# Long self attention in a decoder kernel: inverse softmax sums copied over rows by DMA, and three rotating pairs of banks

**Profile.** How to read it: one execution, slowest core, us unless ns; L and a number is a source line. 1 busy time by engine, 2 the same in 40 slices (tenths; PEclk the granted TensorE clock), 3 DMA queues, 4 the chain that set the end, 5 groups by cost and what they waited for, 6 DMA issues and landing times.

```text
span 2131.0 us, 27189 instructions
## 1 busy us (share of the span) xinstructions
PE 1814.4 (85%) x10505; PEld 1033.6 (49%) x10505; DVE 1087.0 (51%) x2162; ACT 850.8 (40%) x1406; POOL 516.0 (24%) x574
## 2 busy tenths in 40 slices
PE   4598898877997988979888988798988978979888
PEld 3354654633354555543445564434554643455546
DVE  5576476553654553346455534562645255636442
ACT  2222222213643453336343533463534425625342
POOL 2476276200350021005300300071003001700120
PEclk7799899987998989989999898899998988989899
DMA  7000000000000000000000000000000000000000
GB/s 199 1 1 0 0 0 0 0 0 0 1 1 0 1 1 1 6 0 1 1 1 1 1 1 6 0 1 1 1 1 1 1 6 0 1 1 1 1 1 6
DMA packets 18260, 13.27 MB, mean 6 GB/s; under 512 B 7643, under 2 KB 14783, under 8 KB 18143
## 3 DMA queue, kind: packets, MB, share of 16 engines
q1 hardware_dynamic: 17951, 11.65, 1.9%
q10 hardware_dynamic: 192, 0.02, 0.0%
HBM read 10.55 MB, written 1.05 MB: 5 GB/s over the span
## 4 chain that ended last, share of the span: by engine, by line
PE 66%; issue 10%; DVE 7%; ACT 6%; POOL 5%; POOLq 5%; DVEq 1%; DMA 0%; SPq 0%; ACTq 0%
PE PSUM L1255 6%; PE PSUM L1432 5%; PE PSUM L1424 5%; PE PSUM L422 4%; PE PSUM L1332 4%; PE PSUM L1303 4%; PE PSUM L378 3%; PE PSUM L1319 2%; POOLq L863 2%; PE PSUM L1397 2%; POOLq L861 2%; POOL OTA L865 2%; POOL OTA L860 2%; PE PSUM L400 2%; PE PSUM L1315 2%
## 5 line engine op out<-in xcount | busy, mean ns | idle before, releaser
L577 DVE TENSOR_REDUCE negmax<-PSUM 128x2 f32<-128x1024 f32 (+3 forms) x256 | 256.5, 1016 | 138.6 <-PE PSUM L384 81.8
L233 POOL TENSOR_TENSOR rstd<-var,neg_half 128x4 f32<-128x4 f32 (+1 forms) x33 | 33.5, 1015 | 973.9 <-DVE var L223 888.5
L559 ACT ACTIVATE PTA<-PSUM 128x1024 f32<-128x1024 f32 (+1 forms) x224 | 214.3, 963 | 107.3 <-PE PSUM L422 106.3
L1255 PE MATMUL PSUM<-PTA,VA 128*64 128x512 f32 x512 | 146.5, 650 | 4.7 <-ACT OTA L538 2.2
L1687 ACT ACTIVATE PTA<-PSUM,V 128x512 f32<-128x512 f32 x128 | 88.0, 687 | 136.1 <-PE PSUM L1424 133.1
L639 POOL TENSOR_TENSOR QXA<-QXA,PTA 128x1024 f32<-128x1024 f32 x56 | 132.7, 2370 | 35.2 <-ACT PTA L559 31.8
L422 PE MATMUL PSUM<-QSTACK,KSTACK 64*128 64x512 f32 (+3 forms) x512 | 116.0, 473 | 22.3 <-ACT PTA L559 9.0
L2019 DVE TENSOR_REDUCE nmax<-PSUM 128x1 f32<-128x589 f32 x128 | 97.7, 766 | 65.0 <-PE PSUM L1309 65.0
L1424 PE MATMUL PSUM<-YT,W 128*128 128x512 f32 x256 | 127.1, 646 | 0.0
L1432 PEld LDWEIGHTS PSUM<-W,PTA 128*128 128x128 f32 x1024 | 118.2, 192 | 10.0 <-issue 9.9
L1432 PE MATMUL PSUM<-W,PTA 128*128 128x128 f32 x1024 | 119.7, 275 | 0.0
(11 more groups left out here) (415 smaller groups left out, 3709.6 us busy)
## 6 DMA issues: line engine op xcount, KB each, us to landing
W<-in_L_ffn_W_dram SPq DMA_DIRECT2D x1, 2048.0 KB
out_dram<-X SPq DMA_DIRECT2D x4, 256.0 KB, 2.3
PTA<-in_L_attn_Wc_dram SPq DMA_DIRECT2D x1, 640.0 KB
PTA<-in_L_attn_Wo_dram SPq DMA_DIRECT2D x1, 512.0 KB
Wkv<-in_L_xattn_Wkv_dram SPq DMA_DIRECT2D x1, 512.0 KB
KMA<-in_L_attn_ttt_proj_dram SPq DMA_DIRECT2D x1, 256.0 KB
QXA<-in_L_ffn_w_up_dram SPq DMA_DIRECT2D x1, 256.0 KB
QXA<-in_L_ffn_w_down_dram SPq DMA_DIRECT2D x1, 256.0 KB
```

The costliest lines, as they stand in the source:

```text
L559: A.activation(probs, PSUM[:, at:at + 2, 0:probs.shape[2]], ACT.Exp).then_inc(m_exp, 1)
L577: last = Vv.tensor_reduce(negmax[:, s % 2, t, :], PSUM[:, k:k + 2, at:at + a.width(t)], AX.X, ALU.max, negate=True)
L1255: last = T.matmul(PSUM[e * VD:(e + 1) * VD, 6, :], V1[:, c, h * VD:(h + 1) * VD], full.probsT(s, c)[:, e, :], start=(c == 0), stop=(c == Q ...
```

**Old kernel.**

| | us |
|---|---|
| median of 3 runs | 2134.19 (2133.84 to 2134.27) |
| time of the profiled execution | 2132.76 |
| its span (first to last instruction) | 2131.0 |
| long self attention, loop and tail, batch row 0 | 553.5 to 638.7 |

**Reference program.**

```python
H = 16; dh = 8; dv = 64                       # 16 heads, 512 queries, 512 keys
cp = leaky_relu(representations @ Wc.T + bc)
q, k, v = split(cp)                           # q, k: 8 columns a head; v: 64 columns a head
attn = softmax(q @ k.T / SCALE, axis=-1)      # per head, 512 x 512
out = attn @ v                                # per head, 512 x 64
proj = leaky_relu(out.reshape(T, 16 * 64) @ Wo.T + bo)
return representations + proj
```

**Change tried.**

- `spread` is no longer called in the loop; only stacks 6 and 7 are spread by PE, after the loop. For stacks 0 to 5 SP waits for `invert` (`m_inv`) and starts 8 DMAs, each from one row of `inv_pair` (128 fp32) to 64 rows of a new buffer `inv_rows[s % 2]`; the semaphores of two load groups are used again for them.
- `normalise` of stacks 0 to 5 reads `inv_rows` in SBUF in place of bank 7, and runs one loop turn later: `normalise(s-3)` where `normalise(s-2)` stood, and `normalise(5)` after the loop, ahead of `invert(7)`.
- In the loop `scores_T` and `tile` rotate together over the bank pairs 0, 2 and 4. `scores_T` k waits for the maxima of tile k+5 (at the end for exp k-3), and tile n waits for exp n-8, which is the exp of the `scores_T` before the one just ahead of it on PE.
- `inv_pair` moves to the first 256 columns of `PB`; `inv_rows` lies in `YT` and in `PB`. `sums` waits for `m_inv` where it waited for `m_norm`.

```diff
--- before.py
+++ after.py
@@ -195,7 +195,7 @@
             return PSUM[:, i, 0:n]
 
 
-        s_x, s_w0, s_wt, s_wr, s_out = (sem(n) for n in ("x_loaded", "raw_loaded", "ttt_loaded", "rest_loaded", "stored"))
+        s_x, s_w0, s_wt, s_wr, s_out = (sem(n) for n in ("x_loaded", "raw_loaded__odd_replicated", "ttt_loaded__even_replicated", "rest_loaded", "stored"))
         s_const, s_swap = sem("consts_ready"), sem("halves_swapped")
         s_absum, s_thr, s_tern = (sem(n) for n in ("abs_sums", "abs_total", "ternary_ready"))
         s_tr, s_ev = sem("prep_transposed"), sem("prep_evacuated")
@@ -329,10 +329,10 @@
             def score_bank(self, n):
                 if self.causal:
                     return 0 if n < 5 else 2 * ((2 * n - 8) % 3)
-                return 0 if n < 6 or n % 2 else 2
+                return 0 if n < 7 else 2 * ((2 * n - 12) % 3)
 
             def scoresT_bank(self, k):
-                return 2 * ((2 * k + 1) % 3) if self.causal else 4
+                return 2 * ((2 * k + 1) % 3)
 
         full = Paired(0, False, "p p v v" + 6 * " t p v" + " x t")
         causal = Paired(1, True, "p p t p t p t p p t p x t p")
@@ -369,8 +369,10 @@
                 else:
                     if i == 0 or n == 6:
                         pe.wait_ge(m_stacked, a.stacks(b, PAIRS if n == 6 else 2 * (s // 2) + 2))
-                    if n:
-                        pe.wait_ge(m_max, a.tiles(b, n if n < 6 else n - 1))
+                    if n >= 8:
+                        pe.wait_ge(m_exp, a.tiles(b, n - 7))
+                    elif n and n < 7:
+                        pe.wait_ge(m_max, a.tiles(b, n))
                 for t in a.query_tiles[i]:
                     at, w = a.query_column(t), a.width(t)
                     for e in range(2):
@@ -406,15 +408,13 @@
                 k = a.units * s + i
                 if i == 0:
                     pe.wait_ge(m_rows, a.stacks(b, s + 1))
-                if a.causal:
-                    if k == 0:
-                        pe.wait_ge(m_stacked, a.stacks(b, PAIRS))
-                    elif k + 3 < a.units * PAIRS:
-                        pe.wait_ge(m_max, a.tiles(b, k + 4))
-                    else:
-                        pe.wait_ge(m_exp, a.tiles(b, k - 2))
-                elif k >= 1:
-                    pe.wait_ge(m_exp, a.tiles(b, k))
+                before = k + (3 if a.causal else 5)
+                if k == 0:
+                    pe.wait_ge(m_stacked, a.stacks(b, PAIRS))
+                elif before < a.units * PAIRS:
+                    pe.wait_ge(m_max, a.tiles(b, before + 1))
+                else:
+                    pe.wait_ge(m_exp, a.tiles(b, k - 2))
                 for c in a.key_chunks[i]:
                     at, w = a.key_column(c), SEQ - a.first(c)
                     for e in range(2):
@@ -439,14 +439,13 @@
                     pe.wait_ge(m_acc, b * (PAIRS - 1) + s + 1)
                     pe.wait_ge(m_rows, a.stacks(b, min(s + 3, PAIRS)))
                     if s:
-                        pe.wait_ge(m_norm, b * PAIRS + s)
+                        pe.wait_ge(m_inv, b * PAIRS + s)
                     last = sum_rows(7, lambda e: acc[s % 2][:, e * SEQ:(e + 1) * SEQ], True, True)
                 last.then_inc(m_sums, 1)
 
             def spread(s):
 
                 pe.wait_ge(m_inv, b * PAIRS + s + 1)
-                pe.wait_ge(m_rows, a.stacks(b, min(s + 4, PAIRS)))
                 for t in range(QT):
                     for e in range(2):
                         at = t * LANE + 16 * e
@@ -500,8 +499,6 @@
                 scores_T(s, 2)
                 tile(ahead + 2)
                 value(s, 1)
-                if s >= 2:
-                    spread(s - 2)
                 scores_T(s, 3)
                 tile(ahead + 3)
                 value(s, 2)
@@ -593,8 +590,13 @@
 
             def normalise(s):
                 dve.wait_ge(m_outs, a.groups(b, s + 1))
-                dve.wait_ge(m_spread, b * PAIRS + s + 1)
-                Vv.tensor_tensor(OT[:, s, :], OT[:, s, :], bank(1 if s == PAIRS - 1 else 7), ALU.mult).then_inc(m_norm, 1)
+                if s < PAIRS - 2:
+                    dve.wait_ge((s_wt, s_w0)[s % 2], (N_WT, N_W0)[s % 2] + 8 * 16 * (b * (PAIRS - 2) // 2 + s // 2 + 1))
+                    factors = inv_rows[s % 2]
+                else:
+                    dve.wait_ge(m_spread, 2 * b + s - PAIRS + 3)
+                    factors = bank(1 if s == PAIRS - 1 else 7)
+                Vv.tensor_tensor(OT[:, s, :], OT[:, s, :], factors, ALU.mult).then_inc(m_norm, 1)
 
             def tile(n):
                 if n < a.units * PAIRS:
@@ -615,11 +617,12 @@
                 tile(ahead)
                 tile(ahead + 1)
                 tile(ahead + 2)
-                if s >= 2:
-                    normalise(s - 2)
+                if s >= 3:
+                    normalise(s - 3)
                 tile(ahead + 3)
                 if s:
                     invert(s - 1)
+            normalise(PAIRS - 3)
             invert(PAIRS - 1)
             normalise(PAIRS - 2)
             normalise(PAIRS - 1)
@@ -676,7 +679,9 @@
         acc = [QXA[:, 0:1024], QXA[:, 1024:2048]]
         PBX = [PB[:, 0, :], PB[:, 1, :], VA[:, 2560:2560 + XK]]
         inv = rinv[:, :, :].rearrange("p a b -> p (a b)")
-        inv_pair = [PB[:, i, 0:P] for i in range(2)]
+        PBF = PB[:, :, :].rearrange("p r n -> p (r n)")
+        inv_pair = [PBF[:, P * i:P * (i + 1)] for i in range(2)]
+        inv_rows = [YT[:, :], PBF[:, 2 * P:2 * P + SEQ]]
         KX = KMA[:, 0:4 * XK].rearrange("p (v k) -> p v k", v=4)
         PTX = [PTA[:, 2048 * r:2048 * r + 2048].rearrange("p (k q) -> p k q", k=4) for r in range(3)]
         PTX.append(OTA[:, 2048:4096].rearrange("p (k q) -> p k q", k=4))
@@ -784,6 +789,16 @@
                 for first in (0, 64):
                     load(dst[first:first + 64, :], src[64 - first:128 - first, :], s_swap)
             for b in range(BATCH):
+                for s in range(PAIRS - 2):
+                    sp.wait_ge(m_inv, b * PAIRS + s + 1)
+                    if s >= 2:
+                        sp.wait_ge(m_norm, b * PAIRS + s - 1)
+                    for e in range(2):
+                        for t in range(QT):
+                            at = t * LANE + 16 * e
+                            row = inv_pair[s % 2][at:at + 1, :]
+                            load(inv_rows[s % 2][e * VD:(e + 1) * VD, t * P:(t + 1) * P],
+                                 bass.AP(row.tensor, row.offset, [[2 * XK, 1], [0, VD], [1, P]]), (s_wt, s_w0)[s % 2])
                 sp.wait_ge(s_rowdone, b + 1)
                 sp.dma_start(out[bass.ds(b, 1), :, :].rearrange("o (t p) d -> p (o t) d", p=P),
                              X[:, bass.ds(b * QT, QT), :]).then_inc(s_out, 16)
```

**Outcome.** Change in run time: -0.71%.

The changed kernel takes 2119.5 us (median of 4, 2116.7 to 2121.55) against 2134.2 on the same chip: ratio 0.9929, 95% interval 0.9912 to 0.9946. The forecast was 2117.4, so direction and size are right, and 2119.5 lies inside the forecast's own range of 2112 to 2124.

A forecast was written before the change was run, and what follows sets the result against it. PE, full in a steady turn, bounds the kernel, then the cycle through exp 2. Terms sum to 4.2 us a batch row, 16.8 for four: 2132.76 to 2116.0, so 2117.4 for the median; forecast's range 2112 to 2124, wider range 2110 to 2150.

The forecast's parts named there:

- the cycle through exp 2: Steady loop turn: exp 2, tile(4s+10), PE's work to turn_maxima, max_rows, next exp 2; 8.45 us against 8.92.
- turn 0: First loop turn: scores_T(0,1) no longer waits behind exp 0, only the tile after it does; 0.6 us gained.
- turn 1: Second loop turn: 8.80 us becomes 8.45 to 8.47; 0.33 us gained.
- turns 2 to 5: Steady loop turns: each falls from 8.92 to 8.45 us, 0.47 gained and not 0.9.
- turn 6: No tile behind unit 3; value(6,2), waiting for exp 2, could start at 616.34 instead of 616.84; 0.5 us gained.
- turn 7: Last loop turn: no max_rows, so the exps run early and the spread's 0.9 us comes off in full.
- The DMAs: SP's copies of a stack's factors: there about 7.1 us after invert, at most 12.8, hidden by 13.4 of slack.
- One sign of being wrong: DVE idling before normalise with a DMA as releaser; forecast was that DVE never waits for the DMAs.
- Normalise and the split: DVE beside POOL: normalise stays about 0.69 us in POOL's gap; POOL's idle falls 0.78 to 0.3, subtraction 0.19 ahead.
- the rival that ended on the slower side: POOL shuts out DVE's split, 2.4 us per turn hit: 2146 (some turns, chance 0.12) or 2176 (all, 0.07).
- PE alone as the bound: Loop: exps come earlier, so a turn falls to PE's own work, 8.0 us; total 2108; chance 0.08.
- The gain is hidden: Waits of 0.1 to 0.4 us a turn at four instructions give the 0.47 back; 2124 to 2139; chance 0.12.

The follow-up runs named there:

- one turn less: Changed kernel with normalise(s-2) where normalise(s-3) stands, factors still by DMA: 2184.6 us, ratio 1.023 to the kernel before.
- turns of 8.25: Changed kernel with sums(s-1) moved ahead of tile(4s+10) on PE: 2131.0 us, ratio 0.9939 to the kernel before.
- POOL's wait: Changed kernel with sums(s-1) ahead of tile(4s+10), and POOL's first addition also waiting for the next stack's split: 2107.8 us, ratio 0.9873 to the kernel before.
- the place of normalise: Changed kernel with exp 2 ahead of max_rows(s+1) on ACT and normalise(s-3) right behind the split on DVE: 2101.4 us, ratio 0.9851 to the kernel before.
- the run with exp 2 first: Changed kernel with exp 2 moved ahead of max_rows(s+1) on ACT: 2145.3 us, ratio 1.0051 to the kernel before.
- four copies: Changed kernel with four useless 128x512 DVE copies at the end of the stage, some 2 us a row: 2110.3 us, ratio 0.9894 to the kernel before.
- the kernel before with four copies: Kernel before with four useless 128x512 DVE copies behind the stage, 1.9 to 2.2 us a row: 2124.9 us, ratio 0.9958.
- the DMA part alone: Changed kernel with the old score banks and their waits put back, factors still by DMA: 2105.0 us, ratio 0.9888 to the kernel before.

**Why the prediction was right.**

The order of reasons held at each step. The bound is the cycle through exp 2: shown by the tile's releaser, by 8.77 with the spread alone gone, and by 8.05 once exp 2 is moved ahead. The sum was 16.8 us and the stage gave 13.1. The rows of the kernel before take 85.2, 85.4, 85.4 and 85.3 and not all 85.2, as the forecast had it; the difference lies in turn 0. By the terms of the sum for a batch row:

```
                 forecast   measured (row 0)
turn 0             0.6        0.09
turn 1             0.33       0.22
turns 2 to 5    4 x 0.47    4 x 0.39
turn 6             0.5        0.49
turn 7             0.9        0.87
sum                4.2        3.2
```

*Turns 1 to 5* were sized 0.1 too high each. I took the way from the tile to the next `turn_maxima` from a turn in which the tile follows without a stall, 5.45. Here the tile has stood still, and `value` starts 583.03 - 582.60 = 0.43 behind it, where an unstalled one has 580.87 - 580.54 = 0.33. So 5.55 + 2.94 + 0.05 = 8.54, and PE idles 0.23 ahead of the tile where some 0.4 was expected. What makes the 0.1 was not tried; the same is seen at turn 0 below.

*Turn 0* is the term that failed: 0.6 was forecast, 0.09 is left in batch row 0 and 0.16 in the other three. PE's timelines of turn 0, from exp 0 to the first value product, and the last value product; before, then after:

```profile
555.85 0.80 PE L422 MATMUL PSUM<-QSTACK,KSTACK 64*128 64x512 f32 x2 [1.60 <-ACT PTA L559]
556.44 0.63 PE L378 MATMUL PSUM<-KSTACK,QSTACK 64*128 64x512 f32 x2
557.00 1.97 PE L1255 MATMUL PSUM<-PTA,VA 128*64 128x512 f32 x4
...
564.15 1.25 PE L1255 MATMUL PSUM<-PTA,VA 128*64 128x512 f32 x4
```

```profile
558.22 0.80 PE L380 MATMUL PSUM<-KSTACK,QSTACK 64*128 64x512 f32 x2 [1.45 <-ACT PTA L556]
558.94 1.98 PE L1270 MATMUL PSUM<-PTA,VA 128*64 128x512 f32 x4
...
566.10 1.50 PE L1270 MATMUL PSUM<-PTA,VA 128*64 128x512 f32 x4
```

The pair of products did come out of the wait, and it was worth 556.44 - 555.85 = 0.59. But the tile that now waits starts 0.15 behind the end of exp 0 (558.07), where `scores_T(0,1)` had started 0.06 behind it (555.79), and the value product follows the tile by 0.72 and not 0.56. So only 0.34 is left at the first value product. Counted from the stage's start (553.51 and 555.79), the last one starts at 10.64 before and 10.31 after: the 0.33 is still there. But the stretch at a granted clock of 0.50, 10.2 us in both (554.3 to 564.5 and 556.7 to 567.0), ends at 11.0 and 11.2 of the same count. It did not get shorter with the work, so more of this product runs at the low level, it takes 0.25 longer, and 0.09 remains. In the other rows the stretch ends at the same count in both kernels, and 0.16 remains. I had sized the gain as the whole pair at 0.57 of the clock, and left out what the waiting tile gives back and that the clock did not rise earlier.

*The DMAs.* Issues follow each other by 0.64 us in the median, not 0.47 (8 of them take 5.0 to 5.6); the landing of 3.4 is as estimated. The chain is 8.0 to 8.5 us where 7.1 was forecast and 12.8 the bound. All 192 of the kernel, DMA issues with count, KB and median to landing:

```profile
YT<-PB SPq DMA_DIRECT2D x96, 32.0 KB, 3.4
PB<-PB SPq DMA_DIRECT2D x96, 32.0 KB
```

The slack swallows it, and one turn less does not (2184.6). One sign of being wrong did appear: DVE idles 1.79 us ahead of `normalise(5)` with a DMA as releaser, once in each row, since that stack has no third turn of slack. The forecast had this normalise done before the sums of stack 7; it starts as they end, and costs nothing there.

*Normalise and the split.* Normalise takes 0.68 to 0.69 in turns 3 to 6 (2.87 in turn 7, where nothing waits for it); POOL's idle time ahead of its first addition falls from 0.78 to 0.40, 0.1 more than forecast, in a turn 0.09 longer than forecast. (The gap of 0.3 behind the new normalise is 2.60 - 2.20 = 0.4 by the forecast's own figures, which changes nothing.) So the subtraction is 0.30 ahead of POOL and not 0.19, and the rival that ended on the slower side did not come. It was a real one: with turns of 8.25 the subtraction lost the race, with turns of 8.05 normalise and then the cast did, and a turn so hit cost 3.7 to 5.8 us more, as PE's wait (2.2 to 2.6) is followed by work at half the clock, which the rival's 2.4 left out. That these turns came and went with POOL's wait and with the place of normalise shows the lock between DVE and POOL as the cause. The rule of the Trainium skill, page "SBUF — State Buffer", section "SBUF: two separate sides", says that whoever starts first keeps the shared port pair for the whole instruction. The traces agree, even for a lead of 0.01 us. The cast of one operand is shut out here as well (2.03 in the run with exp 2 first, where it takes 0.17 at 607.87 with POOL at rest).

PE alone as the bound (2108) did not come: PE is busy for 8.18 of 8.54 us. "The gain is hidden" holds only for the 0.1 in each turn; the upper end given for it, 2139, is slower than the kernel before and follows from no term of the sum.

Of the 14.7 us between the medians, 13.1 are read from the stage. The remaining 1.6 are not assigned: the profiled execution was the slowest of its four, with 2.3 more ahead of the first stage. That the total came out in the range is in part luck: the forecast has no term for the rest of a row, and here that did not move (327.3 to 327.7 in both profiles). With four copies behind it the same stage came with a total of 2110.3, outside the range of 2112 to 2124.

**What to carry to other kernels.**

Work that fills the hole of a wait costs nothing until the wait moves; before taking it out, look for the wait that it covers, and take out both. Here the two parts gave 6.1 and 2.1 us of the stage alone and 13.1 together. When a turn gets shorter, the next thing to look at is the order in which DVE and POOL reach SBUF: here a margin of 0.3 us decided over 3.7 to 5.8 us a turn, and one moved instruction or one wait restored the order. Compare kernels by the stage that was changed, since the total also holds how the rest falls in with the granted clock.

**What the runs showed that was not expected.**

The part of a batch row outside the stage, which no edit of the stage touches, takes 319 to 328 us. Windows of the kernel before, 130 to 150 us behind its first stage (PEclk is the third column from the right):

```profile
768.68:778.68 10.00, 8.98 (x56) 6.65 (x58) 5.73 (x10) 5.25 (x8) 3.27 (x12) 0.53 0.00 1
778.68:788.68 10.00, 9.48 (x93) 4.53 (x91) 5.49 (x10) 4.92 (x7) 3.34 (x13) 0.78 0.01 2
```

The same windows of the kernel before with four copies, behind its first and its third stage:

```profile
771.33:781.33 10.00, 8.37 (x96) 5.10 (x92) 7.47 (x13) 6.69 (x9) 4.29 (x16) 1.00 0.00 0
781.33:791.33 10.00, 9.47 (x114) 5.53 (x106) 7.24 (x13) 6.59 (x10) 4.31 (x16) 1.00 0.01 2
1586.81:1596.81 10.00, 8.87 (x60) 6.44 (x59) 6.01 (x10) 5.25 (x7) 3.25 (x12) 0.55 0.01 2
1596.81:1606.81 10.00, 9.64 (x95) 4.78 (x93) 5.07 (x9) 4.94 (x7) 3.23 (x12) 0.76 0.00 0
```

In one and the same kernel, the first row keeps the upper level, 2.4 GHz, through this stretch and counts 96 + 114 = 210 PE instructions in 20 us; the third falls towards the lower one, 1.2 GHz, and counts 155. Its distance is 327.8, that of the first 321.6. A granted clock that is lower by 0.45 and 0.24 over 10 us each makes 6.9 us of lost clock, about the difference of 6.2; over the whole distance the clock is 0.92 in the first row and 0.90 in the third, so there is some loss elsewhere too. PE was busy for 8.4 to 9.6 of 10 us in all of them. Why the fall spares some rows, and what in the work ahead decides it, stays open: the copies only show that moving the work by 2 us is enough in some rows and not in others. It fits that the DMA part alone, with a slower stage, has a lower total than the change (its distances are 319.5, 319.2 and 321.4, and in none of them does the clock fall in this stretch).
